# Cross-attention with a routed feed-forward block: the bias of the exponential made per head in one GpSimd operation

### Which function is being tuned?

```python
def attention(x, cond):                       # x: layer-normed, 2048 x 256; cond: 512 x 256
    q = (x @ Wq + bq) * scale; k, v = split(cond @ Wkv + bkv)     # per head
    q = round_sym(q, axis=-1); k = round_sym(k, axis=-1); v = round_sym(v, axis=keys)
    p = softmax(q @ k.T, axis=-1)             # 2048 x 512 for each of 16 heads
    p = round_unsigned(p, axis=-1)            # to 255 levels of the row's maximum
    return (p @ v).reshape(-1, 256) @ Wp + bp

def ffn(x):                                   # x: layer-normed
    e = argmax(x @ router_w.T)                # one of 8 experts for each token
    g, u = bitlinear(x, wg[e]), bitlinear(x, wu[e])
    return bitlinear(square(relu(g)) * u, wd[e])

x = x + attention(layernorm(x), ctx)
x = x + ffn(layernorm(x))
```

### What does the change do?

Before, POOL made a pair's biases with a product of 128x2 elements into `nb0`, a wait for that product's signal, and a sum of 128x2 elements with a constant tile into `nb`; one signal told ScalarE that both were there. After, POOL runs one `tensor_scalar` for each head, a product with a per-partition scalar and a sum with a constant, each on 128x1 elements and each with a signal of its own. ScalarE waits before each exponential for that head's signal, instead of once for the pair. `carry` is called ahead of the two operations: a semaphore increment on POOL's queue that stands behind the waits. `nb0`, its signal and the constant tile go.

```diff
-        ln_levels = sb("ln_levels", [P, 2], fp32)
...
-        nb0 = sb("nb0", [P, 2, 2], fp32)
...
-        nb0_done = signal("nb0_done", PAIRS)
-        nb_done = signal("nb_done", PAIRS)
+        nb_done = signal("nb_done", HEADS)
...
 def exps(t, pair):
-                after(act, nb_done, t, pair + 1)
...
                 for j in range(2):
                     hd = 2 * pair + j
+                    after(act, nb_done, t, hd + 1)
                     nc.scalar.activation(low[:, j, :, 0], scores[i][:, j, :], ACT.Exp,
                                          bias=nb[:, i, j:j + 1], scale=q_scale[:, parity(t), hd:hd + 1],
...
 def bias(t, pair):
                 after(pool, exp_done, before, 2 * b_pair + 2)
-                nc.gpsimd.tensor_tensor(nb0[:, i, :], s_max[:, i, :],
-                                        q_nscale[:, parity(t), 2 * pair:2 * pair + 2], ALU.mult) \
-                    .then_inc(nb0_done.sem, 1)
-                after(pool, nb0_done, t, pair + 1)
-                nc.gpsimd.tensor_tensor(nb[:, i, :], nb0[:, i, :], ln_levels[:, :], ALU.add) \
-                    .then_inc(nb_done.sem, 1)
+                carry(pool, "pool")
+                for j in range(2):
+                    hd = 2 * pair + j
+                    nc.gpsimd.tensor_scalar(nb[:, i, j:j + 1], s_max[:, i, j:j + 1], q_nscale[:, parity(t), hd:hd + 1],
+                                            math.log(LEVELS), ALU.mult, ALU.add).then_inc(nb_done.sem, 1)
...
-            nc.vector.memset(ln_levels[:, :], math.log(LEVELS))
```

### Where does the old version spend its time?

One profiled execution on the slowest core, in us unless ns is written; L12 is line 12 of the kernel. 1 busy time (PEld: TensorE's weight loads), 2 busy tenths in 40 slices (PEclk: granted clock), 3 DMA queues, 4 the chain that ended last, 5 costly groups with the idle time before them and its releaser, 6 DMA issues.

```text
span 384.7 us, 9043 instructions
## 1 busy us (share of the span) xinstructions
PE 318.7 (83%) x2466; PEld 180.5 (47%) x2482; DVE 327.0 (85%) x720; ACT 294.4 (77%) x710; POOL 184.8 (48%) x537
## 2 busy tenths in 40 slices
PE   0955699779799989988899999998998998885953
PEld 0542244335455555545455555555555554444632
DVE  5877999998979999999989899999899998883641
ACT  1389698987978888888888888888989889883221
POOL 6320448874434545454545454545454544442322
PEclk9965555657978999999989898999899999897997
DMA  7981566645686686767875757676868788963000
GB/s 243 346 327 30 109 133 102 136 89 100 137 124 128 115 139 141 137 141 139 153 136 123 147 114 147 125 146 132 141 134 137 146 136 124 150 131 68 20 23 27
DMA packets 155746, 50.72 MB, mean 132 GB/s; under 512 B 146429, under 2 KB 153085, under 8 KB 155710
## 3 DMA queue, kind: packets, MB, share of 16 engines
q1 hardware_dynamic: 152990, 43.22, 59.6%
q10 hardware_dynamic: 2720, 7.08, 5.1%
HBM read 12.33 MB, written 2.10 MB: 38 GB/s over the span
## 4 chain that ended last, share of the span: by engine, by line
DVE 25%; PE 25%; ACT 17%; issue 16%; POOL 8%; DMA 6%; SPq 2%; POOLq 1%; DVEq 0%; ACTq 0%
DVE s_max L898 14%; ACT probs L560 12%; PE scores L1355 5%; DMA probsT<-probs 5%; POOL nb L696 3%; PE back L1445 3%; PE ffn L1433 3%; PE front L1329 3%; POOL nb L692 2%; PE scores L1316 2%; PE ffn L1478 2%; PE heads_out L1373 2%; POOL w_raw L765 2%; ACT maskT L504 1%; PE back L1447 1%
## 5 line engine op out<-in xcount | busy, mean ns | idle before, releaser
L560 ACT ACTIVATE probs<-scores,nb,q_scale 128x512 uint8<-128x512 f32 x256 | 196.8, 778 | 42.7 <-POOL nb L696 42.3
L898 DVE TENSOR_REDUCE s_max<-scores 128x2 f32<-128x1024 f32 x128 | 155.2, 1214 | 18.4 <-PE scores L1355 17.6
L1355 PE MATMUL scores<-kT,qT 48*128 48x512 bf16 x256 | 86.7, 433 | 23.2 <-ACT probs L560 19.1
L692 POOL TENSOR_TENSOR nb<-s_max,q_nscale 128x2 f32<-128x2 f32 x128 | 31.0, 242 | 132.8 <-DVE s_max L898 122.2
L1355 PEld LDWEIGHTS scores<-kT,qT 48*128 48x128 bf16 x256 | 20.4, 94 | 81.4 <-ACT probs L560 57.8
L1433 PE MATMUL ffn<-gu_w,am 128*128 128x512 bf16 x210 | 55.1, 383 | 1.1 <-issue 0.4
L1373 PEld LDWEIGHTS heads_out<-V,probsT 128*128 128x128 f16 x1024 | 37.6, 98 | 34.8 <-issue 24.3
L560 ACT ACTIVATION_READ_ACCUMULATOR probs<-scores,nb,q_scale 128x1 f32 x256 | 51.2, 200 | 0.0
L1373 PE MATMUL heads_out<-V,probsT 128*128 128x16 f16 x1024 | 46.4, 172 | 4.2 <-DMA probsT<-probs 4.2
L696 POOL TENSOR_TENSOR nb<-nb,ln_levels 128x2 f32<-128x2 f32 x128 | 39.2, 307 | 10.0
L1478 PE MATMUL ffn<-dn_w,hm 128*128 128x256 bf16 x256 | 39.2, 305 | 3.0 <-DVE hm L1153 3.0
(11 more groups left out here) (168 smaller groups left out, 515.3 us busy)
## 6 DMA issues: line engine op xcount, KB each, us to landing
w_raw<-in_w_experts ACTq DMA_DIRECT2D x8, 768.0 KB, 10.4
x_ln<-in_x SPq DMA_DIRECT2D x16, 128.0 KB, 2.4
x_res<-in_x SPq DMA_DIRECT2D x16, 128.0 KB, 2.4
probsT<-probs SPq DMA_TRANSPOSE x128, 3.1
out_x<-y SPq DMA_DIRECT2D x16, 128.0 KB, 1.8
ctxT<-in_ctx_t ACTq DMA_DIRECT2D x1, 512.0 KB, 5.7
wkv_sb<-in_wkv SPq DMA_DIRECT2D x1, 512.0 KB, 7.2
bias_row<-in_biases SPq DMA_DIRECT2D x1, 260.0 KB
```

What stands on the lines that cost most here:

```text
L560: nc.scalar.activation(low[:, j, :, 0], scores[i][:, j, :], ACT.Exp, bias=nb[:, i, j:j + 1], scale=q_scale[:, parity(t), hd:hd + 1], accum ...
L692: nc.gpsimd.tensor_tensor(nb0[:, i, :], s_max[:, i, :], q_nscale[:, parity(t), 2 * pair:2 * pair + 2], ALU.mult) \
L898: nc.vector.tensor_reduce(s_max[:, pair % 2, :], scores[pair % 2][:, :, :], axis=AX.X, op=ALU.max) \
L1355: last = nc.tensor.matmul(scores[pair % 2][:, j, :], qT[r, parity(t), pair, :], kT[r, pair, :], start=True, stop=True)
```

### What were the times without the change?

| | before |
|---|---|
| median of three runs | 383.78 us (383.06, 383.78, 386.17) |
| profiled execution, its own time | 386.52 us |
| span of the profiled execution, first to last instruction | 384.7 us |
| VectorE busy | 327.0 us, 85% |
| TensorE busy | 318.7 us, 83% |
| ScalarE busy | 294.4 us, 77% |
| POOL busy | 184.8 us, 48%, 537 instructions |
| granted TensorE clock, mean | 0.866 |
| chain that ended last, by engine | DVE 25%, PE 25%, ACT 17%, issue 16%, POOL 8%, DMA 6% |
| of that, the two lines of the bias | POOL L696 3%, POOL L692 2% |

### What was expected?

VectorE, the fullest engine, was taken as the bound: 21 waits each 250 ns shorter give 5.2 us in 220 us, 7.4 us over 310 us, half counted as 3.5 us; forecast 380.3 us, range 375.0 to 385.5 us.

### What happened to the run time?

Run time went up by 0.99%.

| | before | after |
|---|---|---|
| median, first comparison | 385.38 us (6 runs, 383.06 to 387.38) | 388.90 us (6 runs, 387.86 to 390.01) |
| ratio, 95% interval | | 1.0099 (1.0056 to 1.0142) |
| median, second comparison, below | 386.67 us (13 runs, 384.61 to 389.40) | 386.26 us (10 runs, 384.90 to 387.81) |
| ratio, 95% interval | | 0.9994 (0.9961 to 1.0026) |

What follows compares the result with a forecast made beforehand.

Steps and rivals of the forecast that it cites:

- the forecast gain: Whole kernel: 3.5 us less from an earlier bias, giving 380.3 us; faster by over 1% had a chance of 0.45.
- a bias 250 ns earlier: POOL's bias for the first head: ready after 375 ns instead of 627 ns, so 250 ns earlier.
- the old product and sum: POOL's bias before: product 242 ns, gap 78 ns and sum 307 ns, 627 ns in the mean.
- this hold-up: On POOL: the carry moves the first operation towards VectorE's masking product, so it can be held up in the sum's place.
- half of the gain: Over the 310 us in which biases are made: 7.4 us, half counted as other waits come up behind, 3.5 us.
- The operation on one column: POOL's scalar form on one column: estimated at 250 ns, near the small product.
- The increment: The carry on POOL's queue ahead of the first operation: taken to add 125 ns.
- the bias stands on the loop: Middle of the kernel: VectorE waits 10.2 us for scores, these for ScalarE, which waits 28.1 us for the bias.
- The second head's bias: Second exponential of a pair: its bias is ready long before, as it stands behind the first exponential's 778 ns.
- The way to a slower kernel: One-column operations cost 400 ns, the first inside the masking product; bias 0.1 us later, about 389 us; slower chance 0.12.

### Why was the prediction wrong?

**What the change is worth, and the main cause.** Neither comparison shows the forecast gain: the first had the changed kernel 1.0% slower (388.90 against 385.38 us), the repeated one had the two equal (386.26 against 386.67 us, ratio 0.9994, 0.9961 to 1.0026). The gain is missing because the change hardly moves the moment of the bias: the bias that the first exponential needs is written 0.747 us behind the row maxima instead of 0.790 us, 0.043 us earlier, in both traces of each kernel. Two experiments price that roughly. The product without the sum made the bias 0.383 us earlier and the kernel 10.5 us faster (374.39 against 384.86 us), and the increment on POOL's queue alone made it 0.111 us later and the kernel 8.1 us slower (393.0 against 384.86 us), so 0.043 us is worth 10.5 x 0.043/0.383 = 1.2 us or 8.1 x 0.043/0.111 = 3.1 us. This is an estimate, as neither run changed the bias alone: the first also took 27.8 us of work off POOL, and in the second the granted clock between 121 and 330 us was 0.94 against 0.96. The repeated comparison's interval, from 1.5 us faster to 1.0 us slower, leaves room for the lower figure. A part may also be taken back elsewhere, which the forecast had no term for: POOL is busy 26.9 us longer, and VectorE's wait for the inverse deviation that POOL makes for the layer norm ahead of the feed-forward block rose from 1.0 us in both traces of the kernel before to 4.3 and 4.0 us. That was not tried alone.

**The step that failed: a bias 250 ns earlier.** The forecast took 627 ns for the old product and sum, a mean that includes the sums held up by VectorE, and set against it 250 ns for the new operation plus 125 ns for the increment ahead of it, a figure without any hold-up. Like was not compared with like. Where nothing holds POOL up, the old pair takes 0.47 us and not 0.627, so the gain in such a unit was 0.04 to 0.07 us. Where VectorE's masking product follows the maxima, the new operation is held itself: it starts 0.28 us behind the maxima, where the old product started at 0.16 us and slipped in ahead, and the first operation of the fifth unit took 0.77 us in the mean. In that unit the bias comes later than before, 1.04 us instead of 0.98 us. The forecast named this hold-up and counted half of the gain, 3.5 us, for it and for other waits; of the 0.250 us, 0.043 us was left.

On that hold-up the Trainium skill, in "GPSIMD Engine Reference", section 1 (Specifications), says that GpSimd's SBUF interfaces are shared with VectorE, with contention from VectorE instructions that have two SBUF inputs. The trace agrees: the masking product reads two SBUF tiles, and beside it POOL's operation of 268 ns took about 0.77 us in the fifth unit.

**What was right.** The operation on one column was put at 250 ns and takes 268 ns undisturbed. The increment was put at 125 ns: from the maxima to POOL's first operation it went from 159 to 282 ns in the median. That the bias stands on the loop through ScalarE, TensorE and VectorE was right. The forecast put a bias 250 ns earlier at 7.4 us and then counted half of it; the product alone gave 10.5 us for 383 ns, in proportion 6.9 us for 250 ns, so the price was near before the halving. The second head's bias is ready in time in seven units of eight; in the third, where the second operation is held, its exponential starts 0.1 us late.

**The way to a slower kernel** that the forecast named was slower operations and an increment that puts the first one inside the masking product in most units, for 389 us. The first median was 388.9 us, but that agreement is luck: the operations are 268 ns, VectorE holds the first one in three units of eight (0.77, 0.85 and 0.60 us in the fifth, sixth and eighth, where it had held the old product or sum as well), and the bias comes earlier in the mean.

**Where the 3.5 us of the first comparison sat.** One of its six executions of the changed kernel was traced. There three steps around the expert matmuls took 3.88, 3.85 and 4.59 us instead of 2.36, 2.28 and 2.91 us. In the one in tile 10 the granted clock was 0.50, TensorE's 1.2 GHz, after 3 us in which it had been busy for 2.07 us, and four matmuls took 1.91 us instead of 1.03 us. In tile 12 the clock was 0.50 from 282 to 285 us, and over the step of tile 14 its mean was 0.63. A second trace of the changed kernel had none of these steps and a second trace of the kernel before had one. So in the traced executions the loss sat where the clock fell on the expert matmuls. That the five others lost their time there too is not shown, and the mean granted clock does not tell: it was 0.867 in the traced execution and 0.866 in that of the kernel before. With TensorE's idle time filled by one more matmul for each unit, both kernels took 0.997 to 0.998 of the time of before; as they were equal in the repeated comparison without it too, that does not settle the cause of the first. The forecast had no term for the clock.

The Trainium skill, in "TensorE: Matmul & The Clock Gate", Part 1, says that the clock is halved or full by how busy TensorE has lately been. The rows agree in that the fall to 0.50 in tile 10 came behind a stretch with idle time. They do not show what decides where a fall comes: in tile 8 of the same trace TensorE was busy for 1.63 of 2 us and kept the full clock behind it, where the second trace of the kernel before, also busy for 1.63 of 2 us, fell to 0.50.

**What stays open.** All six runs of the changed kernel in the first comparison lay above all six of the kernel before; in the second comparison the two overlap. Whether the clock fell on costly places in all six and why, and whether the change makes that any likelier, is not settled. The second comparison ran on another chip than the experiments on the bias and the filling, and a difference between chips is not excluded. The new operations without the increment ahead of them were not tried.

### What carries over to other kernels?

Before one operation is set against two, split the two's mean into the undisturbed case and the held-up one, and place the new operation's start on the timeline of the engine that holds it up: 0.12 us of a semaphore increment decided here which instruction met VectorE's masking product. A step on a loop over two buffers can be priced by lengthening it and by shortening it; here 0.11 us more came with 8.1 us and 0.38 us less with minus 10.5 us. What else such a run changes, here the other engine's load and the clock, limits the price to a rough one. Where the traces of one kernel show TensorE's clock falling at different places, a difference of 1% from one set of runs is not yet a property of the change.

### What did the runs show of the hardware?

A one-column `tensor_scalar` with a per-partition scalar took 268 ns on POOL in the median where a two-column `tensor_tensor` took 196 ns, so one fused operation saved less than the count of instructions suggests. One increment on POOL's queue between a wait and an operation cost 0.10 us ahead of the old product and 0.12 us ahead of the new operation. A POOL operation of 0.20 us that started 0.08 us ahead of VectorE's masking product was not held up, and one that started 0.01 us into it took 0.72 us. A stretch of TensorE at half clock cost 1.4 to 1.7 us where it fell on the expert matmuls ahead of a score, and the same kernel was seen with three such steps and with none.
